# State-space layer: one table change where there were three, and the gate joined to the state sum instead of to the step size

**Trace summary.** One profiled execution on the slowest core, in us unless ns is written; L12 is line 12 of the kernel. 1 busy time (PEld: TensorE's weight loads), 2 busy tenths in 40 slices (PEclk: granted clock), 3 DMA queues, 4 the chain that ended last, 5 costly groups with the idle time before them and its releaser, 6 DMA issues.

```text
span 70.2 us, 2035 instructions; the slowest of 8 cores (69.3 to 70.2 us)
## 1 busy us (share of the span) xinstructions
PE 61.5 (88%) x870; PEld 35.0 (50%) x870; DVE 37.0 (53%) x105; ACT 42.5 (61%) x73; POOL 8.2 (12%) x19
## 2 busy tenths in 40 slices
PE   5976997998999998989989999999996799799450
PEld 2313654665685864556864665344423234288310
DVE  3520149965894405507954004728999890993040
ACT  3304695053734965477897285729795899527930
POOL 6202812207400160000000000000000000000000
PEclk9999999999999999999999999999999999999999
DMA  0959999100000000000000000000000000000002
GB/s 0 199 91 284 299 290 325 66 0 9 0 5 0 0 0 0 9 0 0 0 5 0 0 9 0 0 9 0 0 0 0 0 9 0 0 0 0 9 0 84
DMA packets 1449, 2.99 MB, mean 43 GB/s; under 512 B 288, under 2 KB 928, under 8 KB 1440
## 3 DMA queue, kind: packets, MB, share of 16 engines
q1 hardware_dynamic: 1296, 2.71, 14.3%
q10 hardware_dynamic: 144, 0.15, 0.7%
HBM read 2.71 MB, written 0.15 MB: 41 GB/s over the span
## 4 chain that ended last, share of the span: by engine, by line
PE 60%; ACT 13%; DVE 11%; DMA 6%; issue 5%; ACTq 1%; SPq 1%; DVEq 0%
PE ps L376 8%; PE ps L549 7%; DMA pack_x_sb<-pack_x 6%; PE ps L540 5%; PE ps L579 3%; PE ps L507 3%; PE ps L564 3%; PE ps L316 2%; DVE dt L1029 2%; PE ps L637 2%; PE ps L327 2%; PE ps L434 2%; ACT L826 2%; ACT L706 2%; PE ps L452 2%
## 5 line engine op out<-in xcount | busy, mean ns | idle before, releaser
L549 PE MATMUL ps<-x_tok,pack_d_sb 64*64 64x288 f32 x96 | 6.8, 411 | 0.0
L1023 DVE SCALAR_TENSOR_TENSOR yb<-xc,pack_c_sb,zs 128x576 f32<-128x576 f32 x4 | 3.3, 814 | 5.5 <-ACT xc L774 5.5
L376 PE MATMUL ps<-xa,pack_q_sb 128*32 128x288 f32 x36 | 5.1, 406 | 0.4 <-DVE xb L878 0.4
L376 PE MATMUL ps<-xb,pack_q_sb 128*32 128x288 f32 x36 | 5.0, 407 | 0.0
L549 PEld LDWEIGHTS ps<-x_tok,pack_d_sb 64*64 64x64 f32 x96 | 3.3, 132 | 3.1 <-issue 1.2
L316 PE MATMUL ps<-idle 128*128 128x128 f32 x32 | 4.8, 288 | 0.0
L316 PEld LDWEIGHTS ps<-idle 128*128 128x128 f32 x32 | 4.0, 191 | 1.1 <-issue 1.1
L782 ACT ACTIVATE dt<-ps,pack_c_sb 128x576 f32<-128x576 f32 x4 | 2.7, 737 | 2.3 <-PE ps L564 2.3
L323 PE MATMUL ps<-const-bfloat16-1.0 128*128 128x512 bf16 (+1 forms) x8 | 3.4, 598 | 0.8 <-PEq L1257 0.8
L774 ACT ACTIVATE xc<-ps,pack_c_sb 128x576 f32<-128x576 f32 x4 | 3.0, 740 | 1.2 <-PE ps L549 1.2
L540 PE MATMUL ps<-x_tok,pack_d_sb 32*64 32x288 f32 x96 | 3.7, 413 | 0.0
(11 more groups left out here) (213 smaller groups left out, 139.3 us busy)
## 6 DMA issues: line engine op xcount, KB each, us to landing
pack_r_sb<-pack_r SPq DMA_DIRECT2D x1, 966.5 KB, 8.4
pack_d_sb<-pack_d SPq DMA_DIRECT2D x1, 544.0 KB, 9.9
pack_c_sb<-pack_c SPq DMA_DIRECT2D x1, 373.5 KB, 10.7
pack_q_sb<-pack_q SPq DMA_DIRECT2D x1, 288.0 KB, 5.7
pack_b_sb<-pack_b SPq DMA_DIRECT2D x1, 154.5 KB, 4.9
pack_x_sb<-pack_x ACTq DMA_DIRECT2D x1, 144.0 KB, 2.6
pack_x_sb<-pack_x SPq DMA_DIRECT2D x1, 144.0 KB, 4.0
out<-fin SPq DMA_DIRECT2D x2, 72.0 KB, 1.6
```

Source lines behind the costliest of these rows:

```text
L376: last = mm(bank(CONV_BANK[g], HALF, slice(C * t, C * (t + 1))), weights[:, k, a], (xb if a else xa)[:, HH * c + k:HH * (c + 1) + k, 0:G], ...
L549: last = mm(bank(2 * SLOT[d] + kind, HALF, part_rows(h)), w_conv[rows, k, block], window(d, k)[rows], start=(begins and k == 0), stop=(k = ...
L1023: v.scalar_tensor_tensor(out=yb[:, d], in0=xc[:, d], scalar=part("D"), in1=zs[:, d], op0=ALU.mult, op1=ALU.mult).then_inc(g_ready, 1)
```

**Starting point.**

| | before |
|---|---|
| median of 3 runs | 72.22 us |
| the profiled execution's own time | 72.09 us |
| its span (slowest core; all cores 69.3 to 70.2) | 70.2 us |
| TensorE busy | 61.5 us (88%) |
| ScalarE busy | 42.5 us (61%) |
| VectorE busy | 37.0 us (53%) |
| GpSimd busy | 8.2 us (12%) |
| chain that ended last | TensorE 60%, ScalarE 13%, VectorE 11%, DMA 6% |
| granted clock of TensorE, mean of each core | 0.987 to 1.000 |

**Reference program.**

```python
xp = xf @ in_w
xi, z = jnp.split(xp, 2, axis=-1)
xc = silu(depthwise_conv3x3(xi) + conv_b)
Bs, Cs = jnp.split(xc @ xproj_w, 2, axis=-1)
dt = softplus(Bs @ dt_w + dt_b)
y = dt * jnp.sum(Bs * Cs, axis=-1, keepdims=True) + xc * D
y = y * silu(z)
y = layernorm(y, nrm_g, nrm_b) @ out_w
...
agg = (o1 + flip(o2) + flip(o3) + flip(o4)) / 4.0
x = agg + shortcut
```

**Modification.** ScalarE applies Silu to all four convolutions, then loads the Softplus table once and takes all four step sizes. VectorE multiplies S by the gate as soon as S is there (`gated_state`), for all directions, and by dt later (`stepped`); it no longer adds the terms of directions 0 and 1. TensorE adds them instead: `centre` and `by_pixel` run once on yb and once on dt for every direction. TensorE's order and the PSUM slots change with it.

```diff
--- before.py
+++ after.py
@@ -236,9 +236,9 @@
         TURN_BANK = (4, 5, 6, 7)
         LN_N1, LN_N2, LN_1 = range(3)
         GATE_SLOT, SLOT = (0, 2, 2, 0), (1, 3, 2, 0)
-        STATE_SLOTS, STEP_SLOTS, SUM_SLOTS, CENTRE_SLOTS = (1, 2), ((3, 1), (0, 1)), ((3, 1), (3, 2)), (3, 0, 3, 1)
-
-        VARL_BANKS, OUT_BANKS = ((0, 1), (6, 7)), ((0, 1), (4, 5))
+        STATE_SLOTS, STEP_SLOTS, SUM_SLOTS, CENTRE_SLOTS = (1, 2), (3, 1), ((3, 1), (0, 2)), (0, 3, 1, 3)
+
+        VARL_BANKS, OUT_BANKS = ((0, 1), (2, 3)), ((0, 1), (4, 5))
 
         def bank_pair(b):
 
@@ -566,7 +566,7 @@
 
             def step(g):
                 pe.wait_ge(bs_ready, g + 1)
-                by_direction(g, STEP_SLOTS[g], part("w_dt"), bs, dt_in)
+                by_direction(g, STEP_SLOTS, part("w_dt"), bs, dt_in)
 
             def s_products(g):
                 pe.wait_ge(bc_ready, g + 1)
@@ -599,26 +599,26 @@
             pe.wait_ge(xc_ready, 2)
             states(0)
             convolve_alone(1, (2,))
-            pe.wait_ge(bc_ready, 1)
+            s_products(0)
+            convolve_paired(2)
+            convolve_paired(3)
+            pe.wait_ge(v_ready, 2)
             step(0)
-            convolve_paired(2)
-            pe.wait_ge(dt_ready, 2)
-            s_products(0)
-            convolve_paired(3)
-            pe.wait_ge(yg_ready, 1)
-            centre(0, yb)
             pe.wait_ge(xc_ready, 4)
             states(1)
+            s_products(1)
+            pe.wait_ge(dt_ready, 2)
+            step(1)
+            pe.wait_ge(v_ready, 3)
+            centre(0, yb, stop=False)
+            pe.wait_ge(u_ready, 1)
+            centre(0, dt, start=False)
+            pe.wait_ge(dt_ready, 3)
+            centre(1, yb, stop=False)
             pe.wait_ge(u_ready, 2)
-            step(1)
-            pe.wait_ge(sqL_ready, 1)
-            s_products(1)
-            pe.wait_ge(dt_ready, 3)
-            pe.wait_ge(yg_ready, 2)
-            centre(1, yb)
+            centre(1, dt, start=False)
             pe.wait_ge(dt_ready, DIRS)
-            pe.wait_ge(g_ready, DIRS)
-            centre(3, yb, stop=False)
+            centre(2, yb, stop=False)
 
 
             def by_pixel(g, banks, weights, data, crossed, start=True, stop=True):
@@ -639,15 +639,16 @@
 
             pe.wait_ge(sqL_ready, 2)
             by_pixel(0, VARL_BANKS[0], m64, sqs, True).then_inc(varL_in, 1)
-            pe.wait_ge(v_ready, 3)
-            centre(2, yb, stop=False)
+            pe.wait_ge(g_ready, DIRS)
+            centre(3, yb, stop=False)
             pe.wait_ge(u_ready, 3)
             centre(2, dt, start=False)
             for kind in range(KINDS):
                 pe.wait_ge(u_ready, DIRS + kind)
                 centre(3, dt, (kind,), start=False)
             pe.wait_ge(rsL_ready, 1)
-            by_pixel(0, OUT_BANKS[0], w_out, yb, False).then_inc(out_in, 1)
+            by_pixel(0, OUT_BANKS[0], w_out, yb, False, stop=False)
+            by_pixel(0, OUT_BANKS[0], w_out, dt, False, start=False).then_inc(out_in, 1)
             pe.wait_ge(v_ready, DIRS)
             by_pixel(1, OUT_BANKS[1], w_out, yb, False, stop=False)
             pe.wait_ge(sqL_ready, 5)
@@ -779,7 +780,7 @@
 
             def step_size(d):
                 act.wait_ge(dt_in, d // 2 + 1)
-                fn(dt[:, d], slot(STEP_SLOTS[d // 2][d % 2]), ACT.Softplus, bias=part("dt_b")).then_inc(dt_ready, 1)
+                fn(dt[:, d], slot(STEP_SLOTS[d % 2]), ACT.Softplus, bias=part("dt_b")).then_inc(dt_ready, 1)
 
             def square(d, centred):
                 act.wait_ge(cenL_in, centred)
@@ -797,18 +798,12 @@
 
             for d in range(DIRS):
                 gated(d)
-            convolved(0)
-            convolved(1)
+            for d in range(DIRS):
+                convolved(d)
             table(SOFTPLUS)
-            step_size(0)
-            step_size(1)
-            table(SILU)
-            convolved(2)
-            convolved(3)
+            for d in range(DIRS):
+                step_size(d)
             square(0, KINDS)
-            table(SOFTPLUS)
-            step_size(2)
-            step_size(3)
             square(1, 2 * KINDS)
             table(ROOT)
             deviations_of(0)
@@ -1023,36 +1018,31 @@
                 v.scalar_tensor_tensor(out=yb[:, d], in0=xc[:, d], scalar=part("D"), in1=zs[:, d],
                                        op0=ALU.mult, op1=ALU.mult).then_inc(g_ready, 1)
 
-            def scanned(d):
-                dve.wait_ge(s_in, 1)
+            def gated_state(d):
+                dve.wait_ge(s_in, d // 2 + 1)
+                dve.wait_ge(g_ready, d + 1)
+                v.tensor_tensor(zs[:, d], slot(SUM_SLOTS[d // 2][d % 2]), zs[:, d], ALU.mult).then_inc(v_ready, 1)
+
+            def stepped(d):
                 dve.wait_ge(v_ready, d + 1)
-                v.tensor_tensor(dt[:, d], slot(SUM_SLOTS[0][d]), dt[:, d], ALU.mult).then_inc(u_ready, 1)
-                dve.wait_ge(u_ready, d + 1)
-                v.tensor_tensor(yb[:, d], yb[:, d], dt[:, d], ALU.add).then_inc(yg_ready, 1)
-
-            def gated_state(d):
-                dve.wait_ge(s_in, 2)
-                dve.wait_ge(g_ready, d + 1)
-                v.tensor_tensor(zs[:, d], slot(SUM_SLOTS[1][d % 2]), zs[:, d], ALU.mult).then_inc(v_ready, 1)
+                dve.wait_ge(dt_ready, d + 1)
+                v.tensor_tensor(dt[:, d], dt[:, d], zs[:, d], ALU.mult).then_inc(u_ready, 1)
 
             direct(0)
             direct(1)
             state_products(0)
-            for d in range(2):
-                dve.wait_ge(dt_ready, d + 1)
-                v.tensor_tensor(dt[:, d], dt[:, d], zs[:, d], ALU.mult).then_inc(v_ready, 1)
-            for d in range(2):
-                scanned(d)
+            gated_state(0)
+            gated_state(1)
             direct(2)
+            direct(3)
             state_products(1)
-            direct(3)
+            stepped(0)
             gated_state(2)
-            dve.wait_ge(v_ready, 3)
-            dve.wait_ge(dt_ready, 3)
-            v.tensor_tensor(dt[:, 2], dt[:, 2], zs[:, 2], ALU.mult).then_inc(u_ready, 1)
+            stepped(1)
             gated_state(3)
-            dve.wait_ge(v_ready, 4)
-            dve.wait_ge(dt_ready, 4)
+            stepped(2)
+            dve.wait_ge(v_ready, DIRS)
+            dve.wait_ge(dt_ready, DIRS)
             for kind in range(KINDS):
                 v.tensor_tensor(dt[:, 3, kind], dt[:, 3, kind], zs[:, 3, kind], ALU.mult).then_inc(u_ready, 1)
```

More of the change, by code:

```diff
@@ L283, in build @@
             "conv_ready", "xc_ready", "z_ready", "zs_ready", "b_in", "c_in", "bs_ready", "bc_ready", "dt_in"])
-        (dt_ready, s_in, g_ready, v_ready, u_ready, yg_ready, cenL_in, sqL_ready,
+        (dt_ready, s_in, g_ready, v_ready, u_ready, cenL_in, sqL_ready,
          varL_in) = map(sem, [
-            "dt_ready", "s_in", "g_ready", "v_ready", "u_ready", "yg_ready",
+            "dt_ready", "s_in", "g_ready", "v_ready", "u_ready",
             "cenL_in", "sqL_ready", "varL_in"])
```

**Outcome.** Slower: a run takes 1.5% more time than it did.

The changed kernel took 73.16 us (median of 4 runs, 72.71 to 75.87), the kernel before 72.12 us in the same sitting. The ratio is 1.015, 95% interval 1.0096 to 1.0204: slower by about 1.1 us.

The account below looks back on a forecast made before the run. TensorE was taken to bound the layer between 44 and 61 us; first centring at 54.35, then blocks of 4.3 and 3.0 us and 0.2 waiting, ending near 62.1 against 61.06. Forecast 73.3 us, 8 in 10 between 71.9 and 74.3.

Parts of the forecast that it names:

- The loads saved don't shorten the path.: On ScalarE, two table loads of 1.28 us fewer gain nothing, since Softplus now waits for the last convolution.
- The price of the three blocks: On TensorE, two added centring blocks at 0.54 us each and one w_out block at 0.5, together 1.6 us.
- The wait for the square: On TensorE after the first centring, about 0.2 us of waiting for the square of direction 1.
- The way to the first centring: From convolutions ending near 50.0: Silu 0.74, load 1.28, Softplus 0.69, then two VectorE products of 0.76, ending at 54.35.
- The two additions taken from VectorE: VectorE loses two additions of about 0.76 us; their 1.5 us was counted only in the case for a faster kernel.
- The strongest way to the other side: If VectorE's order or slots held TensorE less, savings outweigh the three blocks: about 71.4 us; no separate chance given.

**Why the prediction was right, and where its reasons were only half right.**

The main cause: the change gives TensorE, the engine that sets the pace of this part, 1.46 us of added work (three blocks at 0.485 to 0.49 us). In the old order 0.93 us of that would have come back from shorter waits for VectorE; in the new order TensorE meets other waits, and only 0.24 us comes back. The loads saved on ScalarE shortened nothing: the kernel before kept its stage (17.33 us) without any of the three. The stage grew from 17.32 to 18.54 us on every core. Split by runs: with the old order and TensorE adding the two terms of directions 0 and 1 it took 17.85 us (0.53 more than before), and the new order added the other 0.69. Split the other way round, the new order with VectorE still adding took 18.93 us (1.61 more than before), and TensorE adding in it gave back 0.39.

- **The time.** Forecast was 73.3 us and 1.1 us more than before, measured 73.16 us with a ratio of 1.015. Setting core 6 of the changed kernel on the clock of the core that the forecast used (0.79 us later at the start of the stage), the first dt came at 52.7 against a forecast 52.8, the first centring at 54.36 against 54.35, and TensorE's last block ended at 62.25 against 62.1. The 62.1 is not quite the sum of the forecast's terms, though: 54.35, 4.3, 3.0 and 0.2 make 61.85. The last block, counted at 0.5 us, lasts 0.70, which accounts for 0.2 of the missing 0.25. Added up by its terms alone the forecast is about 73.0 us.
- **"The loads saved don't shorten the path."** Right. With Silu in place of Softplus and none of the three loads, the kernel before kept its stage (17.33 us) and its time (ratio 1.0014, 0.996 to 1.0067). ScalarE's waits for TensorE of 1.63 and 0.71 us behind two of the loads had said so. The Trainium skill advises, on the page "ScalarE: Activation LUTs", section "Rules for kernel authors": "Group by table-set; do all of one set before switching". The change did this, and here it did not pay, as the loads were hidden and the grouping moved other work. The same page of the Trainium skill, section "What ACT_TABLE_LOAD costs", states about 1283 ns for the load and 1380 ns of drain, 2.66 us for every switch to a different set. The trace agrees on the load (1.28 us). It doesn't agree on the total: in the changed kernel Silu ended at 49.93, and Softplus began at 51.25, 1.32 us later, of which the load takes 1.28, and no drain shows between them; the measurement decides.
- **The price of the three blocks.** Forecast 1.6 us, measured 1.46. The forecast took 0.54 us for a centring block, half of the 1.08 us from the start of the last two such blocks to a block of another kind; in a row they start every 0.485 us. The wait for the square was 0.31 us and not 0.2. The two errors lie on opposite sides.
- **The way to the first centring.** The forecast went over the last Silu, the load, Softplus and two VectorE products. The last Silu, the load, Softplus and the second of these products (the gated state) are the chain that the trace shows, but they are not the only reason for the late start: with the load taken out of the changed kernel its stage lost 0.11 us of 1.28. The path over B, C and S of directions 2 and 3 and over the slot that the centring shares with S is nearly as long. The forecast took one of two nearly tied paths for the only one. That the time came out all the same is luck in this step: either path gives it within 0.11 us.
- **The two additions taken from VectorE.** The forecast let their 1.5 us count only for the other side. In the old order they did count: there the three blocks cost 1.46 us and the stage grew by 0.53, so 0.93 us came back, 0.47 of it from the wait for B of group 1, which fell from 0.66 to 0.19 us. In the new order VectorE adding again made the stage 18.93 us, 0.39 longer than with TensorE adding. So the three blocks alone are not the loss: put into the old order in place of the two additions they cost 0.53 us, and the other 0.69 comes with the new order.
- **The strongest way to the other side** (VectorE and the slots hold TensorE less, 71.4 us) didn't happen. Near 53 us of the kernel before, TensorE waited 0.66 us for VectorE's copy of B; in the changed kernel it waits 0.65 us for B*C in its place. Even with the three blocks left out altogether and nobody adding, the changed kernel's ratio was 1.0002 (0.9956 to 1.0047) and its stage 17.53 us, still 0.21 longer than before.

What stays open is what the new order's 0.69 us consist of. In the starts of TensorE's blocks 0.60 of them lie between B and C of directions 2 and 3 and the next centring: 0.47 where the new order takes S, and waits 0.65 us for B*C, while the old one takes the step sizes, which need only B and wait 0.19; and 0.29 where the step sizes of directions 2 and 3 wait until Softplus has emptied the slots that they share with those of directions 0 and 1; less 0.16 at the centring behind them. That these orders and slots are the cause is argued from the program; a run with step sizes ahead of S, or with a centring block in the gap, was not made.

**What to carry to other kernels.**

Before table loads are grouped, look at what ends the idle time behind each of them: a load behind which its engine still waits for another one costs nothing up to the length of that wait, and the order that removes it can cost more than it brings. Moving additions from VectorE into TensorE's accumulation is paid with whole matmul blocks where TensorE sets the pace; it pays only where it takes away more waiting than the blocks take. Here it was 0.93 us of waiting against 1.46 of blocks in the old order, a loss, and 1.85 against 1.46 in the new one (18.93 us with VectorE adding, 18.54 with TensorE), a gain. And a chain shows one path of several: ask for each link how much later the next one would come anyway, before its duration is counted as a gain.

**What the runs showed that was not expected.**

Two paths of quite different kind, one over a table load of 1.28 us and one over three engines and a PSUM slot, came within 0.11 us of each other, so that taking away the load on the chain left TensorE's first centring 0.1 us earlier (10.02 us after the start of the stage, 10.13 with it). And the stage's length agreed to 0.02 us from core to core (18.52 to 18.54 us on all eight in the changed kernel), while the times of whole runs moved by 1 us and more; for differences of half a us the trace was the better measure than the ratio.
